# A graph layer's segment sum with its operands turned, in two column groups of TensorE

### What does this kernel compute?

```python
h_src, h_dst = node_features[src], node_features[dst]
msg_in = concatenate([h_src, h_dst, edge_features], axis=-1)
messages = silu(msg_in @ W1 + b1) @ W2 + b2
aggregated = segment_sum(messages, dst, num_nodes) / clip(count, 1.0)[:, None]
gate_in = concatenate([node_features, aggregated], axis=-1)
gate = sigmoid(gate_in @ Wg + bg)
transform = tanh(gate_in @ Wt + bt)
updated = gate * node_features + (1.0 - gate) * transform
normed = layernorm(updated) * gamma + beta
out = layernorm(x + normed)
```

### Which lines change?

`agg_products` now has the one-hot matrix as the stationary operand and `h` as the moving one; tiles 0 and 2 of a group go to output partitions 0 to 63 and tiles 1 and 3 to 64 to 127, the two column groups. The result is turned and in two halves: ScalarE copies it to SBUF (`keep_sums`), and one more product with a stacked pair of identities (`shift_sums`) adds the halves and turns them back for `add_window`. On TensorE the node stage stands in slot 0 of the next iteration, and the order of the products of a slot is changed; the VectorE and ScalarE orders follow, and the comparison is split in two around `add_window`. The source numbers of both picked tiles come in one load, and ScalarE copies them to PSUM as float32 words (`keep_sources`; 4096 is added to each number), from where the comparison reads them. Two subtractions over the whole table, which make its second and third bf16 parts, are split in pieces of two blocks.

```diff
-        pfold = pna
+        pfold = pnx
+        psrcb = pna[:, KEPT:KEPT + NQ * P // 2]
...
+            def keep_sums(i, j):
+
+                act.wait_ge(agg_done, i * NG + (j + 1))
+                if not (first(i) and j < SUMS):
+                    act.wait_ge(shift_done, i * NG + (j + 1 - SUMS))
+                nc.scalar.activation(sums[j % SUMS][:, :], pagg[j % SUMS][:, 0:D], ACT.Copy).then_inc(sums_kept, 1)
+
+            def keep_sources(i):
+
+
+                act.wait_ge(srcb_in, i * 16 - 16 * (OPENING - 1))
+                if isinstance(i, int) and i == OPENING:
+                    act.wait_ge(rowsT_ready, NG)
+                else:
+                    take_waits(act)
+                    for q in range(NQ):
+                        act.wait_ge(pick_ready[q], i - OPENING)
+                nc.scalar.activation(psrcb, srcb[:, :].bitcast(F32), ACT.Copy).then_inc(srcb_kept, 1)
...
                 for c in range(GT):
-                    nc.tensor.matmul(pagg[j % SUMS][:, 0:WIN], lhsT=h[:, j, c, :], rhs=onehot[:, j, c, :],
-                                     start=(c == 0), stop=(c == GT - 1))
+                    half_of = (c % 2) * WIN
+                    nc.tensor.matmul(pagg[j % SUMS][half_of:half_of + WIN, 0:D], lhsT=onehot[:, j, c, :],
+                                     rhs=h[:, j, c, :], start=(c < 2), stop=(c >= 2))
                 pe.wait_ge(cnt_kept, i * NG + (j + 1))
-                nc.tensor.matmul(pagg[j % SUMS][:, WIN:2 * WIN], lhsT=cnt_use[DE:P, j:j + 1].to_broadcast([WIN, P]),
+                nc.tensor.matmul(pagg[j % SUMS][:, D + WIN:D + 2 * WIN], lhsT=cnt_use[DE:P, j:j + 1].to_broadcast([WIN, P]),
                                  rhs=ident16[DE:P, DE:P], start=True, stop=True).then_inc(agg_done, 1)
+
+            def shift_sums(i, j):
+
+                pe.wait_ge(sums_kept, i * NG + (j + 1))
+                nc.tensor.matmul(pagg[j % SUMS][:, D:D + WIN], lhsT=sums[j % SUMS][:, :], rhs=pair[:, :],
+                                 start=True, stop=True).then_inc(shift_done, 1)
...
                     if isinstance(i, int) and i == FINAL and j == 2:
                         idle_products(1, 5)
                     if j == 0 and closed(i, 1) is not None:
+                        node_x(*in_turn(closed(i, 1)))
+                        node_bias(*in_turn(closed(i, 1)))
+                    if near(i, j, 2) and not first(near(i, j, 2)[0]):
+                        pre_products(*near(i, j, 2))
+                    if isinstance(i, int) and i == FINAL and j == CLOSE:
+                        node_x(*in_turn(LAST - 1))
+                        node_x(*ENDING)
+                    if near(i, j, -1):
+                        shift_sums(*near(i, j, -1))
+                    if j == 0 and closed(i, 1) is not None:
+                        if is_picked(i, PICKED[-1]):
+                            for q in range(NQ):
+                                pe.wait_ge(pick_ready[q], i - (OPENING - 1))
                         node_agg(*in_turn(closed(i, 1)))
                     if near(i, j, 1) and is_picked(*near(i, j, 1)):
-                        picked_rows((j + 1) % NG, HALF, NB).then_inc(pre_done, 1)
-                    if near(i, j, 2) and not first(near(i, j, 2)[0]):
-                        pre_products(*near(i, j, 2))
+                        picked_rows((j + 1) % NG, HALF, NB).then_inc(pre_done[(j + 1) % NG], 1)
+                    if near(i, j, 2) and is_picked(*near(i, j, 2)):
+                        open_picks(*near(i, j, 2))
+                    if isinstance(i, int) and i == FINAL and j == CLOSE:
+                        idle_products(2, 7)
                     if isinstance(i, int) and i == 1 and j == 2:
                         fold()
-                    if j == 3 and closed(i) is not None:
-                        node_x(*in_turn(closed(i)))
-                        if isinstance(i, int) and i == FINAL:
-                            node_x(*ENDING)
-                            node_agg(*in_turn(LAST - 1))
-                        node_bias(*in_turn(closed(i)))
-                    if isinstance(i, int) and i == FINAL and j == 3:
-                        idle_products(2, 7)
...
                 run_iterations(pe, body)
+                node_agg(*in_turn(LAST - 1))
+                node_bias(*in_turn(LAST - 1))
                 agg_products(FINAL, NG - 1)
+                shift_sums(FINAL, NG - 1)
                 node_agg(*ENDING)
                 node_bias(*ENDING)
...
-            def pick_sources(i, j):
+            def pick_sources(i, j, lo, hi):
 
 
                 q = PICKED.index(j)
-                dve.wait_ge(srcb_in[q], i * 16 - 16 * (OPENING - 1))
-                for b0 in range(0, NB, SPAN):
+                dve.wait_ge(srcb_kept, i - (OPENING - 1))
+                row = psrcb[:, q * P // 2:(q + 1) * P // 2].bitcast(U16)
+                for b0 in range(lo, hi, SPAN):
                     pk = nc.vector.tensor_tensor(pick[q][:, b0:b0 + SPAN, :],
-                                                 srcb[q][:, :].rearrange("p (a e) -> p a e", a=1)
+                                                 row.rearrange("p (a e) -> p a e", a=1)
                                                  .to_broadcast([P, SPAN, P]), node_ids[:, b0:b0 + SPAN, :],
                                                  ALU.is_equal)
-                pk.then_inc(pick_ready[q], 1)
+                if hi == NB:
+                    pk.then_inc(pick_ready[q], 1)
 
             def add_window(i, j, base):
 
-                dve.wait_ge(agg_done, i * NG + (j + 1))
+                dve.wait_ge(shift_done, i * NG + (j + 1))
                 if not (first(i) and j == 0):
                     dve.wait_ge(added, i * NG + j)
                 w = aggcnt[:, :, bass.ds(base, WIN)]
-                nc.vector.tensor_tensor(w, w, pagg[j % SUMS][:, 0:2 * WIN]
+                nc.vector.tensor_tensor(w, w, pagg[j % SUMS][:, D:D + 2 * WIN]
...
-                    if near(i, j, 1):
+                    if near(i, j, 1) and j < CLOSE:
                         prepare(*near(i, j, 1))
+                    if first(i) and j == 0:
+                        dve.wait_ge(part_ready[1], 1)
+                        for b0 in range(0, NB, FEW):
+                            few = slice(b0, min(b0 + FEW, NB))
+                            last = nc.vector.tensor_tensor(parts[:, 2, few, :], rest[:, few, :], parts[:, 1, few, :],
+                                                           ALU.subtract)
+                        last.then_inc(part_ready[2], 1)
+                    if j == 2 and closed(i, 1) is not None and not (isinstance(i, int) and i == FINAL):
+                        norm_pair(closed(i, 1))
+                    picks = near(i, j, NG) and is_picked(*near(i, j, NG))
+                    if picks:
+                        pick_sources(*near(i, j, NG), 0, 2 * SPAN)
                     if back:
                         add_window(*back, base)
-                    if first(i) and j == 0:
-                        dve.wait_ge(part_ready[1], 1)
-                        nc.vector.tensor_tensor(parts[:, 2, :, :], rest, parts[:, 1, :, :],
-                                                ALU.subtract).then_inc(part_ready[2], 1)
+                    if j == 0 and closed(i, 1) is not None:
+                        gate_sum(*in_turn(closed(i, 1)))
                     if j == CLOSE and closed(i) is not None:
                         dve.wait_ge(added, i * NG + CLOSE)
                         count_rows(*in_turn(closed(i)))
-                    if near(i, j, NG) and is_picked(*near(i, j, NG)):
-                        pick_sources(*near(i, j, NG))
-                    if j == 0 and closed(i, 1) is not None:
-                        gate_sum(*in_turn(closed(i, 1)))
+                    if picks:
+                        pick_sources(*near(i, j, NG), 2 * SPAN, NB)
+                    if near(i, j, 1) and j == CLOSE:
+                        prepare(*near(i, j, 1))
+                    if j == 3 and closed(i, 1) is not None:
+                        moments_out(*in_turn(closed(i, 1)), mvs[:, 1, :])
                     if j == 1 and closed(i, 1) is not None:
                         mix_in(*in_turn(closed(i, 1)))
-                    if j == 2 and closed(i, 1) is not None and not (isinstance(i, int) and i == FINAL):
-                        norm_pair(closed(i, 1))
-                    if j == 3 and closed(i, 1) is not None:
-                        moments_out(*in_turn(closed(i, 1)), mvs[:, 1, :])
...
-                        nc.vector.tensor_tensor(rest, pst[:, 0, :, :], parts[:, 0, :, :],
-                                                ALU.subtract).then_inc(rest_ready, 1)
+                        for b0 in range(0, NB, FEW):
+                            few = slice(b0, min(b0 + FEW, NB))
+                            last = nc.vector.tensor_tensor(rest[:, few, :], pst[:, 0, few, :], parts[:, 0, few, :],
```

(91 more changed lines are left out.)

### What does the profiler show before the change?

One profiled execution on the slowest core, in us unless ns is written; L12 is line 12 of the kernel. 1 busy time (PEld: TensorE's weight loads), 2 busy tenths in 40 slices (PEclk: granted clock), 3 DMA queues, 4 the chain that ended last, 5 costly groups with the idle time before them and its releaser, 6 DMA issues.

```text
span 505.2 us, 18228 instructions
## 1 busy us (share of the span) xinstructions
PE 473.2 (94%) x5554; PEld 444.5 (88%) x5554; DVE 396.2 (78%) x1242; ACT 277.7 (55%) x702; POOL 370.5 (73%) x381
## 2 busy tenths in 40 slices
PE   5778999999999999999999999999999999999870
PEld 5768899999999999999999999999999999999740
DVE  8773757788888888878888888887888888887655
ACT  2647675655645655565564565556556456556520
POOL 5787777777777777777777777777777777777731
PEclk9999999999999999999999999999999999999955
DMA  7965545455444445545545444544554545454310
GB/s 221 309 176 154 166 133 125 118 139 141 127 141 122 133 127 140 126 117 143 135 124 142 126 129 126 141 129 117 143 132 126 141 123 132 125 143 134 103 32 13
DMA packets 64150, 67.91 MB, mean 134 GB/s; under 512 B 19590, under 2 KB 44125, under 8 KB 64125
## 3 DMA queue, kind: packets, MB, share of 16 engines
q1 hardware_dynamic: 46877, 39.91, 27.5%
q0 software_dynamic: 11840, 24.27, 19.7%
q10 hardware_dynamic: 5408, 3.42, 2.4%
HBM read 62.66 MB, written 4.89 MB: 134 GB/s over the span
## 4 chain that ended last, share of the span: by engine, by line
PE 81%; DMA 6%; DVE 5%; issue 3%; POOL 2%; SPq 2%; DVEq 1%; ACT 0%; POOLq 0%
PE pre L801 36%; PE pre L786 18%; PE pagg L840 17%; PE pna L776 3%; PE pagg L843 2%; DMA w1d<-in_W 2%; PE pnx L758 2%; POOL gath L507 2%; DMA gath<-psrc_d,idx 2%; DMA win<-pdst_d 1%; DMA src_d<-src 1%; PE pre L829 1%; PE pre L728 1%; SPq L401 1%; DVE pick L1160 1%
## 5 line engine op out<-in xcount | busy, mean ns | idle before, releaser
L507 POOL DMA_INDIRECT gath<-psrc_d,idx x354 | 351.3, 992 | 108.9 <-issue 95.7
L801 PE MATMUL pre<-parts,pick 128*128 128x128 bf16 x3450 | 207.9, 219 | 0.0
L801 PEld LDWEIGHTS pre<-parts,pick 128*128 128x128 bf16 x3450 | 198.5, 98 | 4.6
L641 ACT ACTIVATE h<-pre 128x512 f32<-128x512 f32 x104 | 61.6, 592 | 166.7 <-DVE pre L1152 163.6
L786 PE MATMUL pre<-win,lhs 128*128 128x128 f32 x800 | 113.4, 285 | 2.6 <-issue 1.6
L840 PE MATMUL pagg<-onehot,h 128*128 128x64 f32 x832 | 109.1, 275 | 4.6 <-DVE onehot L1145 3.9
L840 PEld LDWEIGHTS pagg<-onehot,h 128*128 128x128 f32 x832 | 102.0, 193 | 9.4 <-DVE onehot L1145 5.1
L786 PEld LDWEIGHTS pre<-win,lhs 128*128 128x128 f32 x800 | 97.1, 192 | 5.0 <-issue 1.9
L1160 DVE TENSOR_TENSOR pick<-srcb,node_ids 128x640 bf16<-128x640 uint16 x230 | 96.8, 488 | 0.8
L1152 DVE TENSOR_TENSOR pre<-pre,gath 128x512 f32<-128x512 f32 x100 | 63.2, 632 | 20.0 <-issue 7.6
L623 ACT ACTIVATE lhs<-dstb,base_col 64x512 f32<-64x512 int32 x104 | 73.4, 706 | 5.1 <-DMA lhs<-in_efT 4.5
(11 more groups left out here) (145 smaller groups left out, 335.1 us busy)
## 6 DMA issues: line engine op xcount, KB each, us to landing
dstb<-in_dst_flat SPq DMA_DIRECT2D x100, 128.0 KB
lhs<-in_efT SPq DMA_DIRECT2D x100, 128.0 KB
gath<-psrc_d,idx POOLq DMA_INDIRECT x354
win<-pdst_d SPq DMA_DIRECT2D x104, 32.0 KB
xT_blk<-in_xT SPq DMA_DIRECT2D x25, 64.0 KB, 2.4
x_all<-in_x SPq DMA_DIRECT2D x25, 64.0 KB, 3.4
xT_all<-in_xT SPq DMA_DIRECT2D x6, 256.0 KB, 4.4
srcb<-src_d SPq DMA_DIRECT2D x46, 32.0 KB
```

The costliest lines, as they stand in the source:

```text
L507: nc.gpsimd.indirect_dma_start(out=gath[:, j, c, :], out_offset=None, in_=psrc_d, in_offset=bass.IndirectOffsetOnAxis(ap=idx[:, j, c:c + 1 ...
L641: nc.scalar.activation(h[:, j, :, :], pre[j][:, :].rearrange("p (c f) -> p c f", f=D), ACT.Silu).then_inc(h_ready, 1)
L801: mm = nc.tensor.matmul(pre[j][:, PC * D:(PC + 1) * D], lhsT=pick[PICKED.index(j)][:, b, :], rhs=parts[:, k, b, :], start=False, stop=(b = ...
```

### What were the times without the change?

| what | before |
|---|---|
| median of 3 runs (lowest to highest) | 504.68 us (503.48 to 504.70) |
| the profiled execution: its own time / span in the profile | 507.31 us / 505.2 us |
| TensorE matmuls busy (share of the span) | 473.2 us (94%) |
| VectorE busy | 396.2 us (78%) |
| GpSimd busy | 370.5 us (73%) |
| ScalarE busy | 277.7 us (55%) |
| chain that ended last, TensorE's share | 81% |

### Faster or slower?

The kernel now needs 1.4% more time.

The changed kernel takes 513.56 us (median of 4 executions, 511.91 to 514.58), beside 504.69 us of the kernel before on the same chip: a ratio of 1.0136, 95% interval 1.0091 to 1.0182. It is slower by 1.4%. The profiled executions took 507.31 us before and 511.91 us after.

The account below looks back on a forecast made before the run. TensorE was taken to bound the middle; five pass times (0.6 us) plus the 0.24 us shift replace 0.94 us, saving about 11 us over 104 groups, with the last chain 1 us longer: 492 us, 477 to 508.

Parts of the forecast that it names:

- The split table and the moved node stage lie beside TensorE's work, and I give them nothing: Table subtractions and node stage: both changes lie beside TensorE's work and were given no effect on the time.
- In the middle of the run TensorE sets the time: Middle of the run: TensorE busy 71.89 of 72.00 us, in periods of 18 us, VectorE busy 59.96.
- counts in full: TensorE's own work per group changes the time fully; work on other engines only if it makes TensorE wait.
- The size of TensorE's saving: Aggregation per group: 0.94 us becomes 0.84 with shift, saving about 11 us; full overlap leaves 0.47, saving about 24 us.
- for a gain of this size, though hardly for much more than 20 us in all: VectorE in the middle: its idle 12 of 72 us leave room for about 11 us, hardly over 20 us.
- Giving the split of the table's subtractions nothing: Split table: lies beside TensorE's work, so no time was given to it.
- the comparison from PSUM keeps its time: VectorE's comparison: keeps its 2.09 us for five pieces with one operand in PSUM.
- the 0.24 us: Added product that shifts the sums, on TensorE: two passes of about 0.12 us each, 0.24 us per group.

Follow-up runs that it names:

- the best kernel: Changed kernel with ScalarE's copies of the source numbers and of the node products (`xg`) both moved ahead of the silu in slot 0: 499.47 us, ratio 0.9893.

### Why was the prediction wrong?

**The forecast: faster, 492 us (477 to 508), since TensorE sets the time and its products get cheaper. Measured: 513.56 us, a ratio of 1.0136.** The main cause is the place that the moved node stage gave to ScalarE's copy of the node products. The copy (`xg`, 0.41 us from start to start) came to stand between the silu of group 0 and the one-hot rows that TensorE's edge products in slot 1 need. With that one copy moved ahead of the silu, and all else of the change kept, the kernel took 500.33 us, a ratio of 0.9895 (0.9844 to 0.9946). That is 2.4% below the change as it stood, and faster than the kernel before.

**"The split table and the moved node stage lie beside TensorE's work, and I give them nothing": for the node stage this step failed.** It counted work by engine and not the order of the queues. Behind VectorE's add of group 0, ScalarE did 3.6 us of work in a row: silu, `xg`, one-hot rows, sums, tanh and the copy of the source numbers. VectorE, in its own fixed order, waited 0.38 us per iteration for `xg` and 0.63 us for the source numbers, and only then got to the next add of group 0. That closes a ring, a chain of waits that comes back to its start one iteration later, through two engines, neither of which is full: VectorE was busy for 58.71 of 72 us, ScalarE for 43.80. An iteration took 18.46 us where it had taken 18.01, and TensorE waited 0.92 us in each.

**The copy of the source numbers into PSUM, which the prediction passed over on ScalarE, was the second part of that queue.** With the comparison reading the numbers from SBUF again, and no such copy, the ratio was 1.0033 and the iteration 18.01 us. But moving this copy alone out of the way, with `xg` left, gave 1.0201. The iteration was 18.29 us, and the even run of iterations began 4 us later. VectorE's wait only moved from the comparison to the add of the window: that one waited for TensorE's shift, which stood behind the same one-hot rows.

**"In the middle of the run TensorE sets the time", and a change in its own work per group "counts in full": this left out GpSimd, which the prediction does not name.** In the kernel before, GpSimd's gathers followed each other with no gap over 0.31 us from 60 us on, and the 14 of an iteration took 18.01 us, the whole iteration. So TensorE, busy for 71.89 of 72 us, was not the only engine without time to spare. With the turned sums and `xg` ahead of the silu, but the comparison reading SBUF, the kernel took 504.85 us (0.9971, 0.9931 to 1.0011): TensorE's saving was worth next to nothing as long as the gathers were no faster. In all three kernels that compare from SBUF, the one before among them, VectorE had to wait for gathers at some point (6.8, 1.7 and 8.1 us in all), and in none of the five that compare from PSUM. The comparison from PSUM takes GpSimd's need to about 17.5 us; so even the mended order could win only some 0.5 us per iteration, and the best kernel came to a ratio of 0.9893, not the 0.975 that was forecast. Whether GpSimd or TensorE held the kernel before at 18.01 us was not separated: no kernel had the old sums and order with the comparison from PSUM.

**The size of TensorE's saving was right, but it could not reach the end.** The estimate was 0.1 to 0.23 us per group (11 to 24 us over 104 groups); the trace shows 0.94 us before, and 0.59 us for the products plus 0.17 us for the shift after, a saving of 0.18 us. By TensorE's busy time, an iteration fell from 17.98 to 17.46 us, 0.13 us per group. The Trainium skill, "TensorE: Matmul & The Clock Gate", Part 3, says that products in distinct column groups run at once. This case's trace agrees: the eight passes of 128 columns in two column groups take 0.59 us, and the eight passes of 128 columns of the edge products, which use all columns of the array, take 0.99 us, a factor of 1.7. In the trace's records most passes of the turned sums start in pairs, 6 or 7 ns apart, with about 0.11 us from pair to pair (0.16 us after the first); most of those of the edge products start one by one, about 0.11 us apart. In the change's order this was worth nothing: with the aggregation turned back alone the ratio was 1.0057, not above the changed kernel's. A kernel with the old sums and `xg` ahead of the silu was not run, so what the turning alone is worth in the mended order stays open; TensorE was busy for 71.89 of 72 us before, and 17.6 to 17.8 us per iteration were reached only with turned sums.

**The prediction gave VectorE's idle 12 of 72 us as room "for a gain of this size, though hardly for much more than 20 us in all"; that was too generous.** Of the 18.46 us, 1.01 us were waits for ScalarE. The rest, 17.45 us, is VectorE's work and the short gaps between its instructions, and no iteration of the even run got below that in any kernel. From 18.01 us this leaves 0.56 us for each of some 22 even iterations, 12 us. The best kernel reached 17.62 us.

**Giving the split of the table's subtractions nothing was about right.** The first took 4.31 us in place of 3.52 us and the second 4.34 in place of 3.55 us, but the first gate began at 79.73 us in place of 79.29 us, and by the fourth the changed kernel was 0.28 us ahead (134.82 us in place of 135.10 us). The split was not run by itself.

**The prediction took it that the comparison from PSUM keeps its time, and saw no other effect of it; there is one, by way of GpSimd.** The comparison itself is as long as from SBUF (484 and 486 ns). But with `xg` ahead of the silu, the kernel that compares from SBUF took 504.85 us (0.9971) and the one from PSUM 500.33 us (0.9895): GpSimd's gathers took 977 ns each beside 948 ns.

### What carries over to other kernels?

When a change moves a small step into another slot, look in the trace at the queue of the engine that runs it: what stands behind it there, who waits for that, and how long the engine idles ahead of it. A copy whose input is ready belongs ahead of the instruction that the engine waits for, not behind it. And where three engines each need 17.5 to 18 us of an iteration of 18 us (here TensorE, VectorE and GpSimd), the sum of one engine's savings is an upper bound only; what comes out is the longest ring through all queues. An engine with a low busy share can be one of them: GpSimd was busy for 73% of the span before, and the gaps of 0.30 us between its gathers were most of the rest. So look at the gaps too, and not only at the busy time.

### What did the runs show of the hardware that was not expected?

Two float32 passes of 64 columns with a 128-column stationary operand (the shift) took 0.17 us from start to start, not the 0.24 us that eight in a row had suggested (0.94 us).

VectorE's comparison slows GpSimd's gathers when both its operands come from SBUF: in the changed kernel with the numbers in SBUF single gathers took 1.18 to 1.23 us, beside 0.94 us for the others. In its records from 200 to 440 us, the 67 gathers that overlap a comparison took 1051 ns on average, the 119 others 943 ns; in the changed kernel, with one operand in PSUM, it was 945 and 947 ns. The Trainium skill, "SBUF — State Buffer", Summary, says that VectorE with two SBUF inputs and GpSimd reading SBUF keep each other out until the first has finished. The runs agree in direction: the mean of a gather fell from 977 to 948 ns once one operand came from PSUM, and the comparison was no slower. But the slowest gathers grew by about 0.3 us only, beside a comparison of 0.49 us, and no run shows what a gather reads from SBUF, so that this rule is the reason stays open.
